# Rows of B and C of a selective scan: from TensorE products to a DMA round trip through DRAM

### What is the reference?

```python
dbc = jnp.einsum('bld,ed->ble', x, W_dbc)
delta, Bm, Cm = jnp.split(dbc, [R_, R_ + N_], axis=-1)
delta = jax.nn.softplus(jnp.einsum('blr,dr->bld', delta, W_dt) + b_dt)
A = -jnp.exp(A_log)
dA = jnp.exp(delta[..., None] * A)
dBx = (delta * x)[..., None] * Bm[:, :, None, :]
# h[l] = dA[l] * h[l-1] + dBx[l]
_, hs = jax.lax.associative_scan(combine, (dA, dBx), axis=1)
y = jnp.einsum('bldn,bln->bld', hs, Cm)
return y + x * Dp
```

### Which lines change?

VectorE copies the 32 rows in float32 to an SBUF tile `bc`. SyncE's queue stores it to DRAM once per sequence (64 KB) and then loads every row for all partitions: 32 loads of 128 x 2 KB per sequence, into two buffers for B and two for C. The TensorE products, the ScalarE copies, the split into parts and `pick` go away. `drive` now reads two SBUF operands. The row loads stand between the other transfers of the queue, which works in order.

```diff
-        pick = sb("pick", [3 * 2 * NS, 2 * NS], BF16)
...
-        bc_parts = sb("bc_parts", [3 * 2 * NS, L], BF16)
-        bc_rest = sb("bc_rest", [2 * 2 * NS, L])
+        bc = sb("bc", [2 * NS, L])
+        bc_dram = nc.dram_tensor("bc_rows", (2 * NS, L), F32).ap()
...
+        b_row = [sb(f"b_row{k}", [P, L]) for k in range(2)]
...
-                  + sum([lin("b", 1, "dve", [(7,)], n) + lin("c", 1, "act", [(7,)], n) for n in range(NS)], [])
...
@@ queue of SyncE: one exchange per half now, and the row transfers
+            def exchange(at, half):
...
+            def store_rows(seq):
+                b.wait_evac(sp, seq, "dbc0")
+                sp.dma_start(bc_dram, bc[:]).then_inc(rows_stored, 16)
+                sp.wait_ge(rows_stored, seq * 16 + 16)
+            def load_b(seq, n):
+                if n >= 2:
+                    sp.wait_ge(drive_ready, seq * KD * NS + KD * (n - 1))
+                sp.dma_start(b_row[n % 2][:], bc_dram[n].partition_broadcast(P)).then_inc(b_loaded[n % 2], 16)
+            def load_c(seq, n):
+                if n >= 2:
+                    sp.wait_ge(state_used, seq * KD * NS + KD * (n - 1))
+                sp.dma_start(c_row[n % 2][:], bc_dram[NS + n].partition_broadcast(P)).then_inc(c_loaded[n % 2], 16)
...
+                ssm = seq + 1
+                def rows(b_rows, c_rows):
+                    if not isinstance(seq, int) or seq < NSEQ - 1:
+                        for n in b_rows:
+                            load_b(ssm, n)
+                        for n in c_rows:
+                            load_c(ssm, n)
+                if not isinstance(seq, int) or seq < NSEQ - 1:
+                    store_rows(ssm)
+                rows((0, 1), (0, 1))
+                for half in range(KD):
+                    exchange(at[0], half)
+                move_m(seq, 0, 0)
+                move_m(seq, 0, 1)
+                if not isinstance(seq, int) or seq:
+                    store_y(seq - 1, done)
+                rows((2,), ())
+                move_pv(seq, 0, 0)
+                rows((3,), (2,))
+                move_m(seq, 0, 2)
+                rows((4,), (3,))
+                move_pv(seq, 0, 1)
+                rows((5,), (4,))
+                move_m(seq, 0, 3)
+                rows((6,), (5,))
+                move_pv(seq, 0, 2)
+                rows((7,), (6,))
+                rows((8,), (7,))
+                move_pv(seq, 0, 3)
+                rows((9,), (8, 9))
+                exchange(at[1], 0)
+                rows((10,), (10,))
+                exchange(at[1], 1)
+                rows((11,), ())
+                move_m(seq, 1, 0)
+                rows((), (11,))
+                move_m(seq, 1, 1)
+                rows((12,), ())
+                move_pv(seq, 1, 0)
+                rows((13,), (12,))
+                move_m(seq, 1, 2)
+                rows((14,), (13,))
+                move_pv(seq, 1, 1)
+                rows((15,), (14,))
+                move_m(seq, 1, 3)
+                rows((), (15,))
+                move_pv(seq, 1, 2)
+                move_pv(seq, 1, 3)
...
+            store_rows(0)
+            for n in range(NS):
+                load_b(0, n)
+                load_c(0, n)
...
@@ TensorE
-            def ssm_row(seq, n, name):
-                bank = b.wait_free(pe, seq, f"{name}{n}")
-                pe.wait_ge(bc_ready, seq + 1)
-                row = n if name == "b" else NS + n
-                pe.matmul(bank[:], pick[:, row:row + 1].to_broadcast([3 * 2 * NS, P]), bc_parts[:],
-                          start=True, stop=True).then_inc(b.filled["main"], 1)
...
-                        if scan_step(l, i // 2) is not None:
-                            ssm_row(ssm, scan_step(l, i // 2), "bc"[i % 2])
...
@@ ScalarE
-            def ssm_c_row(seq, n):
-                bank = b.wait_filled(act, seq, f"c{n}")
-                wait_past(act, state_used, seq * KD * NS + KD * max(n - 1, 0))
-                act.activation(c_row[n % 2][:], bank[:], ACT.Copy).then_inc(b.evac["main", "act"], 1)
...
-                        elif i % 2 == 0 and i and scan_step(l, i // 2 - 1) is not None:
-                            ssm_c_row(ssm, scan_step(l, i // 2 - 1))
...
@@ VectorE
-                rows = bank[R:R + 2 * NS, :]
-                n2 = 2 * NS
-                sstep(dve.tensor_copy(bc_parts[0:n2, :], rows))
-                sstep.wait()
-                dve.tensor_tensor(bc_rest[n2:2 * n2, :], rows, bc_parts[0:n2, :], ALU.subtract).then_inc(b.evac["main", "dve"], 1)
+                wait_past(dve, rows_stored, seq * 16)
+                dve.tensor_copy(bc[:], bank[R:R + 2 * NS, :]).then_inc(b.evac["main", "dve"], 1)
...
             def ssm_z(seq):
-                n2 = 2 * NS
-                b.wait_evac(dve, seq, "dbc0")
-                sstep(dve.tensor_copy(bc_parts[n2:2 * n2, :], bc_rest[n2:2 * n2, :]))
-                sstep.wait()
-                dve.tensor_tensor(bc_parts[2 * n2:3 * n2, :], bc_rest[n2:2 * n2, :], bc_parts[n2:2 * n2, :],
-                                  ALU.subtract).then_inc(bc_ready, 1)
                 for half in range(KD):
...
             def ssm_drive(seq, n):
-                bank = b.wait_filled(dve, seq, f"b{n}")
+                dve.wait_ge(b_loaded[n % 2], seq * (NS // 2 * 16) + (n // 2 + 1) * 16)
                 for half in range(KD):
                     k = n * KD + half
                     wait_past(dve, state_ready, seq * KD * NS + max(k - 1, 0))
-                    ins = dve.tensor_tensor(drive[half], dx[:, half, :], bank[:], ALU.mult)
-                    ins.then_inc(b.evac["main", "dve"] if half == KD - 1 else drive_ready, 1)
+                    dve.tensor_tensor(drive[half], dx[:, half, :], b_row[n % 2][:], ALU.mult).then_inc(drive_ready, 1)
             def ssm_scan(seq, n):
                 for half in range(KD):
                     k = n * KD + half
                     dve.wait_ge(decay_ready, seq * 2 * NS + k + 1)
-                    if half == 0:
-                        dve.wait_ge(drive_ready, seq * NS + n + 1)
-                    else:
-                        b.wait_evac(dve, seq, f"b{n}")
+                    dve.wait_ge(drive_ready, seq * KD * NS + k + 1)
...
@@ GpSimd
-                b.wait_evac(pool, seq, f"c{n}")
+                pool.wait_ge(c_loaded[n % 2], seq * (NS // 2 * 16) + (n // 2 + 1) * 16)
```

More of the change, by code:

```diff
@@ L50 @@
 ROUND = 12582912.0
-N_DVE_STEP, N_DVE_SSM, N_DVE_MLP = 110, 17, 19
+N_DVE_STEP, N_DVE_SSM, N_DVE_MLP = 110, 15, 19
 LN_PER_SEQ = 5
@@ L277, in build @@
         z_ready, e_ready, h_ready = sem("z_ready"), sem("e_ready"), sem("h_ready")
-        dr_ready, bc_ready = sem("dr_ready"), sem("bc_ready")
+        dr_ready = sem("dr_ready")
         decay_ready, drive_ready = sem("decay_ready"), sem("drive_ready")
+        rows_stored = sem("rows_stored")
+        b_loaded, c_loaded = [[sem(f"{n}_loaded{k}") for k in range(2)] for n in "bc"]
         state_ready, state_used = sem("state_ready"), sem("state_used")
@@ L402, in _ @@
                 load(rowv[:, k, :], a[n].partition_broadcast(P))
[L404 to L416, removed]
+            def exchange(at, half):
+                for n, name in enumerate("qk"):
+                    sp.wait_ge(part2_ready, at["part2"][2 * half + n])
+                    sp.dma_start(a["scratch"][half, 3 * n:3 * n + 3].rearrange("s p t -> p s t"), parts[name][half]).then_inc(qk_stored, 16)
+                sp.wait_ge(qk_stored, at["stored"][half])
+                for j, (qp, kp) in enumerate(zip(QPARTS, KPARTS)):
+                    sp.dma_start(qkT[j:KQK:NPROD, :, half * H // 2:(half + 1) * H // 2, :].rearrange("d n h t -> d n (h t)"),
+                                 a["scratch"][half, qp:4 + kp:3 + kp - qp].rearrange("n (d h) t -> d n (h t)", d=HD)
+                                 ).then_inc(qk_loaded[half], 16)
             def values(seq, v):
@@ L664, in main @@
                     src = x1 if l else xn
-                    if l and ssm is not None:
-                        ssm_row(ssm, SCANS[0], "b")
-                        ssm_row(ssm, SCANS[0], "c")
                     transpose_tok(seq, src, f"in{l}_", lambda: pe.wait_ge(tok_ready, seq * 4 * T + (3 if l else 1) * T))
-                    if l and ssm is not None:
-                        ssm_row(ssm, SCANS[0] + 1, "b")
                     g.wait_evac(pe, seq, f"in{l}_{KD - 1}")
@@ L678, in main @@
                         mm.then_inc(g.filled["main"], 1)
-                        if l and half == 0 and ssm is not None:
-                            ssm_row(ssm, SCANS[0] + 1, "c")
                     token_out(seq, f"v{l}_", w["v"], fT)
@@ L728, in _ @@
                 ssm_dt(0, half)
-            for n in range(NS):
-                ssm_row(0, n, "b")
-                ssm_row(0, n, "c")
             for k in range(T // 2):
@@ L809, in attention @@
                         act.activation(parts[name][half][:, 1, :], rest[n], ACT.Copy).then_inc(part1_ready, 1)
```

(4 more changed lines are left out.)

### What does the profiler show before the change?

The page is one execution under the profiler, slowest core; times in us unless marked ns, Lnnn a source line. Parts: engine busy times, 40 slices in busy tenths (PEclk is TensorE's granted clock), DMA queues, the critical chain, the costliest instruction groups (busy, mean ns, idle before and its releaser), DMA issues. The chain is left out here.

```text
span 5869.2 us, 65117 instructions
## 1 busy us (share of the span) xinstructions
PE 4248.6 (72%) x18192; PEld 2047.7 (35%) x18192; DVE 3972.2 (68%) x6552; ACT 2260.2 (39%) x3269; POOL 1690.2 (29%) x1275
## 2 busy tenths in 40 slices
PE   2577777777777777777777777777777776777877
PEld 0233324333243433324333243332434333243332
DVE  5576676767767576775766767677675767757655
ACT  2234434243443434433344342434424344332423
POOL 5342331323323142330423313233231423303200
PEclk9888778797887988888787897878979888887988
DMA  2110111101111101111101111011111111111011
GB/s 66 36 31 21 44 39 44 38 12 44 44 40 39 33 28 37 44 38 39 44 12 44 41 42 38 12 44 44 42 37 31 29 38 44 38 39 44 8 44 44
DMA packets 117068, 216.77 MB, mean 37 GB/s; under 512 B 15600, under 2 KB 87216, under 8 KB 104128
## 3 DMA queue, kind: packets, MB, share of 16 engines
q1 hardware_dynamic: 116672, 212.02, 12.9%
HBM read 118.11 MB, written 58.72 MB: 30 GB/s over the span
## 5 line engine op out<-in xcount | busy, mean ns | idle before, releaser
L1114 DVE TENSOR_REDUCE mx<-ps_u 128x2 f32<-128x1024 f32 (+3 forms) x1024 | 1004.9, 1017 | 305.9 <-PE ps_u L578 150.9
L836 ACT ACTIVATE wide<-ps_u 128x1024 f32<-128x1024 f32 (+3 forms) x1024 | 851.0, 863 | 595.1 <-PE ps_u L597 322.9
L1394 POOL TENSOR_TENSOR cs<-state,c_row 128x512 f32<-128x512 f32 x480 | 755.9, 1575 | 985.0 <-ACT c_row L767 811.6
L575 PE MATMUL ps_u<-qkT 96*128 96x512 bf16 (+3 forms) x2048 | 720.7, 436 | 306.8 <-DMA qkT<-scratch 234.6
L1007 DVE TENSOR_TENSOR_SCAN state<-decay,drive 128x512 f32<-128x512 f32 x512 | 673.0, 1345 | 133.9 <-POOL cs L1394 110.5
L1398 POOL TENSOR_TENSOR acc<-acc,cs 128x512 f32<-128x512 f32 x480 | 700.8, 1460 | 70.2 <-POOL cs L1394 64.4
L597 PE MATMUL ps_u<-qkT 99*128 99x512 bf16 (+3 forms) x2048 | 642.5, 395 | 89.1 <-DMA qkT<-m_rows 72.8
L618 PE MATMUL ps_o<-wide,v_strip 128*32 128x512 f32 (+3 forms) x4096 | 506.6, 570 | 20.8 <-ACT wide L836 10.5
L1373 POOL TENSOR_SCALAR ve<-mv 128x4 f32<-128x4 f32 x80 | 18.8, 235 | 1648.3 <-DVE mv L1018 1648.3
L575 PEld LDWEIGHTS ps_u<-qkT 96*128 96x128 bf16 x2048 | 208.4, 114 | 707.0 <-issue 299.3
L546 PE MATMUL ps_b<-bc_parts,pick 96*128 96x512 bf16 x512 | 230.2, 450 | 253.7 <-DVE drive L995 194.9
(11 more groups left out here) (197 smaller groups left out, 6534.5 us busy)
## 6 DMA issues: line engine op xcount, KB each, us to landing
qkT<-scratch SPq DMA_DIRECT2D x384, 256.0 KB, 5.0
scratch<-wide SPq DMA_DIRECT2D x128, 384.0 KB, 4.6
fT<-pv SPq DMA_DIRECT2D x128, 128.0 KB, 2.8
zt<-pv SPq DMA_DIRECT2D x128, 128.0 KB, 2.8
x_tok<-in_x SPq DMA_DIRECT2D x16, 512.0 KB, 3.6
out<-base SPq DMA_DIRECT2D x16, 512.0 KB, 3.0
qkT<-m_rows SPq DMA_DIRECT2D x384, 4.0 KB
w_exp<-in_w_exp SPq DMA_DIRECT2D x1, 2048.0 KB
```

Of the source, the lines that this page charges most:

```text
L575: mm = pe.matmul(bank[:, j, 0:n], qT[0:KQK, h, qt * P:(qt + 1) * P], kT[0:KQK, h, 0:n], start=True, stop=bool(l))
L836: act.activation(prob[i % 2][:, u, :, 0:n], bank[:, :, 0:n], ACT.Exp, scale=QK_SCALE).then_inc(g.evac["main", "act"], 1)
L1114: dve.tensor_reduce(mx[:, qt, h:h + 2], bank[:, :, 0:n], AX.X, ALU.max).then_inc(g.evac["main", "dve"], 1)
L1394: pool.tensor_tensor(dst, state[half][:], c_row[n % 2][:], ALU.mult).then_inc(state_used, 1)
```

### What were the times without the change?

| | before |
|---|---|
| time, median of 3 runs (lowest to highest) | 5859.38 us (5856.24 to 5863.28) |
| profiled execution: time / span | 5870.97 us / 5869.2 us |
| PE busy | 4248.6 us (72%), 18192 matmuls |
| DVE busy | 3972.2 us (68%) |
| ACT busy | 2260.2 us (39%) |
| POOL busy | 1690.2 us (29%) |
| mean granted TensorE clock | 0.837 |
| DMA | 216.77 MB, mean 37 GB/s |

### What was expected?

The prediction took VectorE, with TensorE close behind, to bound the scan inside the attentions. Gains of 120 us less costs of 75 us made it 45 us faster, 5815 us, range 5730 to 5900.

### Faster or slower?

Change in run time: +2.8%.

| | before | after |
|---|---|---|
| time, median (lowest to highest), 4 runs each | 5857.81 us (5851.94 to 5863.28) | 6023.97 us (6020.09 to 6026.77) |
| ratio, 95% interval | | 1.0279 (1.0263 to 1.0295) |
| span of the profiled execution | 5869.2 us | 6020.4 us |

A forecast was written before the change was run, and what follows sets the result against it.

The forecast's parts named there:

- 120 us of gains: Whole kernel: TensorE products about 55 us, ScalarE copies about 20, VectorE's wait 25, row splitting 20.
- 75 us of costs: Whole kernel: slower drives about 60 us, and row loads in the queue delaying first maxima 15 us.
- 480 drives at 0.1 to 0.15 us more: Scan on saturated VectorE: drives reading two SBUF operands get slower beside GpSimd, costing about 60 us.
- VectorE as the bound of the attentions: Scan inside the attentions: VectorE bounds first, busy 59.7 of 66 us in the second attention, TensorE close behind at 55.9.
- 55 us for TensorE's products: Late attention slots without row maxima and lower-clock stretches: a quarter of 230 us of removed row products is on the path.
- 20 for ScalarE's copies: Late slots of each attention: removing 153 us of ScalarE copies gives about 20 us.
- 25 for VectorE's wait for the products: VectorE's 29 us wait for the row products should nearly vanish, giving 25 us.
- 20 for the split of the rows: One copy replaces four VectorE instructions per sequence, saving 1.8 us 16 times, 29 us, of which 20 counted.
- The queue: Two row loads between halves of the second exchange may delay first maxima about 1 us in 15 sequences, 15 us.
- The other side: Scan and queue: full drive collisions 150 us, held-back moves 50 us, against 120 gains, about 5940 us; chance of slower 0.23.

### Why was the prediction wrong?

I predicted 5815 us, 45 us faster, as the difference of 120 us of gains and 75 us of costs. Measured were 6024 us against 5858, 166 us slower, outside the range of 5730 to 5900.

**The main cause.** The drive, VectorE's product of `dx` and a row of B, now reads two SBUF tensors, and such a VectorE instruction and a GpSimd instruction exclude each other. The drive went from 678 to 1336 ns, 338 us more of VectorE, in the stage where VectorE is the busiest engine. With nothing but the operand put back to PSUM, and all row loads kept, the changed kernel took 5813 us (ratio 0.9897 to the kernel before, which took 5876 us beside it); with nothing but the operand moved to SBUF, the kernel before took 6128 us (ratio 1.0432). Both read a wrong tile in place of B and leave B out of the result. With GpSimd's instructions cut short, the drive from SBUF took 719 ns.

**The step that failed: "480 drives at 0.1 to 0.15 us more", about 60 us.** I had counted a drive of two SBUF operands as a little slower beside GpSimd. The collision had been seen and its size was off by a factor of nearly four: the drive grew by 0.66 us and its operand cost some 224 us of time. The size came from a group's mean, 896 ns for an instruction of two SBUF tensors, against 692 ns for another that runs where GpSimd rests. That mean mixed instructions that met GpSimd with others that did not. In the timeline of the kernel before:

```profile
3113.14 1.29 DVE L1098 TENSOR_TENSOR wide<-wide 128x512 bf16<-128x512 f32 x2 [0.17 <-ACT wide L809]
```

```profile
3272.91 2.94 DVE L1098 TENSOR_TENSOR wide<-wide 128x512 bf16<-128x512 f32 x2
...
3273.59 1.71 POOL L1394 TENSOR_TENSOR cs<-state,c_row 128x512 f32<-128x512 f32 x1
```

The eight instructions of the group took 7.0 us: two of them, the pair beside GpSimd, took 2.94 us, and the six others (7.0 - 2.94) / 6 = 0.68 us each. An instruction of the pair cost about 1.5 us, not 0.9. The drive meets GpSimd often, as the products and sums of the step before run just then, so the number to use was that of the pair: 480 drives at 1.47 - 0.69 = 0.78 us more are 374 us of VectorE time if all of them meet it, and 338 were measured. That this estimate comes so near is partly luck: of the 512 drives 145 stayed under 0.8 us, and the other 367 took 1.58 us on average.

What holds these engines apart is told by the Trainium skill, "SBUF — State Buffer", section "SBUF: two separate sides": the port pair that VectorE and GpSimd share is an exclusive lock held for the whole instruction, taken by a VectorE instruction with two SBUF inputs against a GpSimd one that reads SBUF. This case's traces agree: the drive's minimum stays at 679 ns and its median is at 1692, about one more microsecond, a GpSimd product of 1.27 us takes 1.71 beside it, and with the drive's operand back in PSUM the median is 677 ns.

**VectorE as the bound of the attentions,** on which the sum rested, held: 333 us more of its busy time became 166 us more of kernel time, though TensorE had 108 us less to do.

**The gains, 120 us less 15 for the queue,** were too high. They were 55 us for TensorE's products, 20 for ScalarE's copies, 25 for VectorE's wait for the products and 20 for the split of the rows. All of the change but the operand was worth about 60 us (45 by the bare medians, 5858 and 5813 us). The last two terms came as VectorE time: the wait went from 29 us to 0.5, and the split's four instructions of 2.47 us per sequence became one of 0.69. The rows of C through DRAM alone were worth nothing (5867 against 5864 us, ratio 1.0004), so the 20 us for ScalarE's copies are not seen, nor is the part of TensorE's 55 us that belongs to C. TensorE's freed time partly became waiting: in the kernel with the PSUM operand it was busy 127 us less than before and waited 178 us instead of 73 for the row maxima to come back by DMA.

**The queue,** charged with 15 us because row loads between the halves of the second exchange might delay the first maxima, did not do so: the first product for the maxima of the second attention starts on average 12.0 us after the q and k parts of the first half are written, before 12.5 us. The q and k loads land in 4.9 us (before 5.0), the attention output in 2.8 (before 2.8), all 128 groups of maxima go out 0.03 us after ScalarE's end as before, and VectorE waited 0.5 us in all for rows of B. What did come late are rows of C: GpSimd waited 63 us in all for them, in steps 3 and 13 of a scan. In the changed kernel that reaches nobody, as the scan waited under 6 us in all. With the PSUM operand GpSimd's wait is 156 us and the scan's wait for GpSimd 141 us instead of 110; whether late rows of C took a part of the missing gain there, no run shows.

**The other side,** "the drives collide fully with GpSimd", while row loads hold back other moves in the queue (150 and 50 us against the gains), was the right rival with 5940 us, still too low: it had 150 us for the drives, where the operand cost 224, it counted the gains of 120 in full, and its 50 us for held back moves are not seen.

### What carries over to other kernels?

Before an operand of a VectorE instruction moves from PSUM to SBUF, ask whether the other is in SBUF too and whether GpSimd works beside it. If both are so, count up to the time of a GpSimd instruction on top for each meeting (here a median of 1.0 us beside products of 1.27, and 0.66 on average over all drives). Take the price of an overlap from the pair in the timeline that overlaps, or from the maximum beside the median, and not from a group's mean. Work taken off TensorE or ScalarE beside a saturated VectorE can be worth little: here 108 us of TensorE and 127 us of ScalarE, with nearly 60 us less of VectorE's waits and splitting, gave 45 to 60 us.

### What did the runs show of the hardware?

- By these traces the two engines take turns by whole instructions, and it costs both sides. A pair of drives took 2.54 us instead of 1.28, about as long as both drives and a GpSimd product of 1.27 us one behind the other, and the product beside it took 1.71 us; a PSUM operand instead of the SBUF one lets the same drive and product overlap with no loss (1.27 us for two drives beside a product of 1.27 us).
- The scan on VectorE is subject to it as well: 1345 ns mean before, 1493 after, 1209 with GpSimd's instructions cut short, with a minimum of 1190 or 1191 in all three.
- Taking small products away from TensorE can lower its clock. Within the scan of sequence 0, which stands alone, in the kernel before, in the one with only the rows of C through DRAM, and in the changed kernel (window, length, busy time of PE, PEld, DVE, ACT and POOL, then the granted clock as a share of 2.4 GHz, DMA share and GB/s):

```profile
76.00:183.00 107.00, 18.86 (x31) 3.24 (x31) 89.93 (x66) 32.91 (x49) 99.24 (x59) 1.00 0.00 0
```

```profile
76.00:183.00 107.00, 9.12 (x15) 1.56 (x15) 89.09 (x65) 22.35 (x32) 100.41 (x59) 0.50 0.12 35
```

```profile
76.00:183.00 107.00, 0.00 (x0) 0.00 (x0) 107.00 (x59) 20.92 (x29) 101.54 (x55) 0.50 0.20 69
```

With all row products TensorE had the upper level, 2.4 GHz, throughout; with those of B alone, and with none, it had 1.2 GHz, in the changed kernel until 215 us, 24 us after that scan's end. VectorE and GpSimd set the pace there, so little hangs on it: from the end of that scan to the first move of the maxima it is 104.4 us before and 104.6 after. But 150 us at half the clock lower the mean of the whole run by about 0.012, and that would look like a slower TensorE everywhere. Single runs differ by as much without any change: their means were 0.823 to 0.842 for the kernel before, and 0.809 to 0.820 for the changed one.
